# Graph attention, layer 1: exponentials below the block diagonal taken by transposes from those above it, and the mask multiplied in by VectorE

## The diff under test

In layer 1 the unit of key tile k and row block b holds exp(sim), which is symmetric until it is masked. Where k lies below the block diagonal (24 of the 64 units), the change makes no similarities: four transposes on TensorE turn the parts of four tiles kept from earlier blocks, and ScalarE does nothing for such a unit. The other 40 units lose their four mask matmuls. In every unit VectorE has a new pass, `e_masked`, which multiplies by (mask >= 0) into a pair of buffers that `e_hi` and `e_lo` then read. That needs the transposed mask in the key tile's layout: during layer 0 the mask is stored to DRAM, and in the last head its tiles are loaded back with transposing DMAs, each once its tile has been read for the last time; GpSimd waits for them before it clears the diagonal. The similarities run four units ahead instead of three, and 16 tiles of exponentials are kept instead of 8.

```diff
+    mask_dram = nc.dram_tensor("mask_kept", [N, N], BF16).ap()
...
+        INV_LEAD, SIM_LEAD, SCALE_LEAD, EXP_LEAD, E_LEAD = 5, 4, 3, 2, 1
         ESLOTS = 4
-        def exists1(b, t):
-            return not isinstance(b, int) or b * NT + t < UNITS1
-        def slot1(t):
-            return prob[:, 2 + (t % SLOTS1) // 4, (t % 4) * CC:(t % 4 + 1) * CC]
-        def sim_bank(t):
-            return score_ps[:, ((t % 4) // 2 + FIN_SLOT) % 2, (t % 2) * CC:(t % 2 + 1) * CC]
+        def keys_of(n):
+            return n % NT
+        def block_of(n):
+            return n // NT
+        def turned_tile(n):
+            return keys_of(n) // CT < block_of(n)
+        SIMS = [n for n in range(UNITS1) if not turned_tile(n)]
+        def nth_sim(n):
+            return SIMS.index(n) + 1
+        def sources(n):
+            return [(keys_of(n) // CT) * NT + block_of(n) * CT + i for i in range(CT)]
+        def last_use(n):
+            if keys_of(n) // CT == block_of(n):
+                return e_made, n + 1
+            m = (keys_of(n) // CT) * NT + block_of(n) * CT + CT - 1
+            assert n in sources(m)
+            return sim_filled, m + 1
+        def released(n):
+            return n - E_LEAD if keys_of(n) // CT == block_of(n) else last_use(n)[1] - 1 - SIM_LEAD
+        SLOTS1 = 4 * (N // 512)
+        slot_of, former = {}, {}
+        holders = {i: None for i in range(SLOTS1)}
+        for n in SIMS:
+            i = min(holders, key=lambda i: (-NT, i) if holders[i] is None else (released(holders[i]), i))
+            assert holders[i] is None or released(holders[i]) < n - INV_LEAD
+            slot_of[n], former[n], holders[i] = i, holders[i], n
+        def slot1(n):
+            i = slot_of[n]
+            return prob[:, (2 + i // 4) % 4, (i % 4) * CC:(i % 4 + 1) * CC]
+        def sim_bank(n):
+            return score_ps[:, ((n % 4) // 2 + FIN_SLOT) % 2, (n % 2) * CC:(n % 2 + 1) * CC]
+        def kept_e(n):
+            return squares[:, 2 * (n % 2):2 * (n % 2) + 2, :].rearrange("p a d -> p (a d)")
+        def bank_read(n):
+            return (e_made, n + 1) if turned_tile(n) else (sim_scaled, nth_sim(n))
...
+                if 3 <= h < 3 + CHUNKS:
+                    for t in range((h - 3) * CT, (h - 2) * CT):
+                        sp.dma_start(mask_dram[t * P:(t + 1) * P, :], mask[:, t, :]).then_inc(mask_kept, 16)
+            sp.wait_ge(mask_kept, 16 * NT)
+            for t in range(NT):
+                sp.wait_ge(unit_emptied, unit("qk", STEPS - NB + t // QT, (t % QT) * NCH + 1)[1] + 1)
+                sp.dma_start(mask[:, t, :], mask_dram[:, t * P:(t + 1) * P], transpose=True).then_inc(mask_turned[t // CT], 16)
...
+                pool.wait_ge(mask_turned[c], 16 * CT)
...
-            def e_hi(b, t):
-                if not exists1(b, t):
-                    return
-                pool.wait_ge(exped, b * NT + t + 1)
-                if not isinstance(b, int) or b * NT + t >= ESLOTS:
-                    pool.wait_ge(pv1_done, b * NT + t - ESLOTS + 1)
+            for n in range(UNITS1):
+                pool.wait_ge(e_made, n + 1)
+                if n >= ESLOTS:
+                    pool.wait_ge(pv1_done, n - ESLOTS + 1)
                 stand(pool, pool_passed)
-                nc.gpsimd.tensor_scalar(e_hl[:, 0, t % ESLOTS, :], slot1(t), 1.0, 0.0, ALU.mult, ALU.add)\
-                    .then_inc(e_hi_made, 1)
-            e_hi(0, 0)
-            for t in range(4):
-                e_hi(0, t + EXP_LEAD)
-            for b in range(CHUNKS - 1):
-                for t in range(4, NT + 4):
-                    e_hi(b, t + EXP_LEAD)
-            for t in range(4, NT):
-                e_hi(CHUNKS - 1, t + EXP_LEAD)
+                nc.gpsimd.tensor_scalar(e_hl[:, 0, n % ESLOTS, :], kept_e(n), 1.0, 0.0,
+                                        ALU.mult, ALU.add).then_inc(e_hi_made, 1)
...
+            def sims(n):
+                if n >= UNITS1:
                     return
-                n = b * NT + t
-                if not isinstance(b, int) or n >= 4:
-                    pe.wait_ge(sim_scaled, n - 3)
+                if n >= 4:
+                    pe.wait_ge(*bank_read(n - 4))
                 elif n < 2:
                     pe.wait_ge(turned_lo, 4)
-                    pe.wait_ge(diagonal_cleared, NT)
                 else:
                     pe.wait_ge(norm_spread, n + 1)
-                keys, blk = slice((t % NT) * P, (t % NT + 1) * P), b + t // NT
-                terms = [(0, 0, 0), (0, 0, 1), (0, 1, 0), (0, 1, 1), (1, 0, 0), (1, 1, 0)]
-                for m, (a, kt, q) in enumerate(terms):
-                    pe.matmul(sim_bank(t), w_hl[:, a, kt, keys], w_hl[:, q, kt, bass.ds(blk * CC, CC)],
-                              start=(m == 0), stop=False, skip_group_check=True)
-                for i in range(CT):
-                    mm = pe.matmul(sim_bank(t)[:, i * P:(i + 1) * P],
-                                   mask[:, block_rows(blk, i), keys].rearrange("p a m -> p (a m)"), ident16[:],
-                                   start=False, stop=True, skip_group_check=True)
+                if turned_tile(n):
+                    pe.wait_ge(exped, nth_sim(sources(n)[-1]))
+                    part = slice((keys_of(n) % CT) * P, (keys_of(n) % CT + 1) * P)
+                    for i, m in enumerate(sources(n)):
+                        mm = pe.transpose(sim_bank(n)[:, i * P:(i + 1) * P], slot1(m)[:, part], ident[:])
+                else:
+                    keys, block_ = slice(keys_of(n) * P, (keys_of(n) + 1) * P), slice(block_of(n) * CC, (block_of(n) + 1) * CC)
+                    terms = [(0, 0, 0), (0, 0, 1), (0, 1, 0), (0, 1, 1), (1, 0, 0), (1, 1, 0)]
+                    for m, (a, kt, q) in enumerate(terms):
+                        mm = pe.matmul(sim_bank(n), w_hl[:, a, kt, keys], w_hl[:, q, kt, block_],
+                                       start=(m == 0), stop=(m == len(terms) - 1))
                 mm.then_inc(sim_filled, 1)
...
-            sims(0, 0)
-            sims(0, 1)
+            sims(0)
+            sims(1)
             seam(SEAM_END)
-            sims(0, 2)
-            for t in range(4):
-                step1(0, t)
-            for b in range(CHUNKS - 1):
-                for t in range(4, NT + 4):
-                    step1(b, t)
-            for t in range(4, NT - 2):
-                step1(CHUNKS - 1, t)
+            sims(2)
+            sims(3)
+            for n in range(UNITS1 - 2):
+                sims(n + SIM_LEAD)
+                pv1(n)
...
+            def log_norms(n):
+                if n >= UNITS1 or turned_tile(n):
                     return
-                n, tk = b * NT + t, t % NT
-                if not isinstance(b, int) or n >= SLOTS1:
-                    act.wait_ge(e_lo_made, n - SLOTS1 + 1)
-                    stand(act, act_passed)
-                elif n == 0:
+                if n == 0:
                     act.wait_ge(norm_spread, 1)
                     act.wait_ge(wh_made, KT * CHUNKS)
                 elif n == CT:
                     act.wait_ge(norm_spread, CHUNKS)
-                nc.scalar.activation(slot1(t), norm_bc[:, bass.ds((b + t // NT) * CC, CC)], ACT.Ln, bias=eps[:, 0:1],
+                elif slot_of[n] == 8:
+                    act.wait_ge(wh_turned, 2 * CHUNKS)
+                if former[n] is not None:
+                    act.wait_ge(*last_use(former[n]))
+                    stand(act, act_passed)
+                tk = keys_of(n)
+                nc.scalar.activation(slot1(n), norm_bc[:, block_of(n) * CC:(block_of(n) + 1) * CC], ACT.Ln, bias=eps[:, 0:1],
                                      scale=norm_col[:, tk:tk + 1]).then_inc(log_made, 1)
-            def inv_norms(b, t):
-                if exists1(b, t):
-                    act.wait_ge(log_made, b * NT + t + 1)
-                    nc.scalar.activation(slot1(t), slot1(t), ACT.Exp, scale=-1.0).then_inc(inv_norms_made, 1)
-            def exp1(b, t):
-                if exists1(b, t):
-                    act.wait_ge(sim_scaled, b * NT + t + 1)
-                    nc.scalar.activation(slot1(t), slot1(t), ACT.Exp).then_inc(exped, 1)
+            def inv_norms(n):
+                if n < UNITS1 and not turned_tile(n):
+                    act.wait_ge(log_made, nth_sim(n))
+                    nc.scalar.activation(slot1(n), slot1(n), ACT.Exp, scale=-1.0).then_inc(inv_norms_made, 1)
+            def exp1(n):
+                if n < UNITS1 and not turned_tile(n):
+                    act.wait_ge(sim_scaled, nth_sim(n))
+                    nc.scalar.activation(slot1(n), slot1(n), ACT.Exp).then_inc(exped, 1)
...
+            for n in range(INV_LEAD):
+                log_norms(n)
+                inv_norms(n)
+                if n == 1:
                     take_v(3)
-            exp1(0, 0)
-            for t in range(4):
-                step1(0, t)
-            for b in range(CHUNKS - 1):
-                for t in range(4, NT + 4):
```

(219 more changed lines are left out.)

## What the kernel has to compute

```python
# x: 2048 x 256; adj: 2048 x 2048, 0/1, symmetric, ones on its diagonal
def _L1_gnn_ref(h, adj, W):
    Wh = h @ W.T
    norms = jnp.linalg.norm(Wh, axis=1, keepdims=True)
    sim = Wh @ Wh.T / (norms * norms.T + EPS)
    mask = (adj > 0) | jnp.eye(N, dtype=bool)
    alpha = jax.nn.softmax(jnp.where(mask, sim, -jnp.inf), axis=1)
    return alpha @ Wh
x = _layernorm(x + _L0_gnn_ref(x, L0_gnn_x2, L0_gnn_v, adj), axis=-1)   # layer 0: 8 heads of masked attention
x = _layernorm(x + _L1_gnn_ref(x, adj, L1_gnn_W), axis=-1)              # layer 1
```

## Baseline

| what | us |
|---|---|
| median of the runs | 795.07 |
| the profiled execution | 793.97 |
| its span | 792.3 |
| PE busy in the span (96%) | 758.5 |
| DVE busy (73%) | 577.4 |
| ACT busy (77%) | 608.3 |
| POOL busy (21%) | 168.5 |
| last pass of VectorE over layer 0's masked scores starts | 539.5 |
| GpSimd's last clearing of a mask diagonal starts | 576.85 |
| first `e_hi` of layer 1 starts | 590.02 |
| a load of 256 KB of x (queries of one head), from issue to landing | 4.3 |

### One profiled run, no edit

One profiled execution on the slowest core, in us unless ns is written; L12 is line 12 of the kernel. 1 busy time (PEld: TensorE's weight loads), 2 busy tenths in 40 slices (PEclk: granted clock), 3 DMA queues, 4 the chain that ended last, 5 costly groups with the idle time before them and its releaser, 6 DMA issues. The chain is left out here.

```text
span 792.3 us, 17015 instructions
## 1 busy us (share of the span) xinstructions
PE 758.5 (96%) x6552; PEld 602.7 (76%) x6552; DVE 577.4 (73%) x1019; ACT 608.3 (77%) x932; POOL 168.5 (21%) x207
## 2 busy tenths in 40 slices
PE   6879999999999999999999999998869999999996
PEld 4657777878777787878877787876458888888885
DVE  5878888888888888888788888885553463463645
ACT  4749888898888889899889888986596556475561
POOL 4049952001101101100100000134822112122120
PEclk9999999999999999999999999999999999999998
DMA  9974337302402400320220220000000000000000
GB/s 275 295 191 155 108 118 156 62 15 54 82 14 55 81 15 19 87 31 15 55 54 15 55 55 2 1 1 2 0 1 1 2 28 1 1 27 1 23 6 27
DMA packets 61791, 43.30 MB, mean 55 GB/s; under 512 B 51728, under 2 KB 56080, under 8 KB 59664
## 3 DMA queue, kind: packets, MB, share of 16 engines
q1 hardware_dynamic: 59648, 41.95, 21.2%
q10 hardware_dynamic: 2064, 0.26, 0.3%
HBM read 25.43 MB, written 2.10 MB: 35 GB/s over the span
## 5 line engine op out<-in xcount | busy, mean ns | idle before, releaser
L598 PE MATMUL turn_ps<-ident,prob 128*128 128x128 f32 x2048 | 261.8, 274 | 0.4 <-ACT pt L852 0.4
L598 PEld LDWEIGHTS turn_ps<-ident,prob 128*128 128x128 f32 x2048 | 238.0, 142 | 26.6 <-issue 0.8
L844 ACT ACTIVATE prob<-prob,neg_max 128x2048 f32<-128x2048 f32 x128 | 257.6, 2020 | 0.8 <-DVE neg_max L1044 0.8
L852 ACT COPY pt<-turn_ps 128x512 f32<-128x512 f32 x360 | 193.9, 603 | 72.0 <-PE turn_ps L598 71.4
L578 PE MATMUL score_ps<-k_hl,q_hl 128*128 128x512 f32 x512 | 185.1, 443 | 10.2 <-DVE neg_max L1044 5.2
L1044 DVE CUSTOM_DVE_ANT_0 prob<-score_ps,mask,neg_max 128x1024 f32<-128x1024 f32 x128 | 164.3, 1284 | 31.3 <-PE score_ps L578 17.2
L1044 DVE CUSTOM_DVE_ANT_0 prob<-score_ps,mask 128x1024 f32<-128x1024 f32 x128 | 155.7, 1217 | 1.4 <-PE score_ps L578 1.0
L649 PE MATMUL o_ps<-pt,raw_v 128*32 128x256 f32 x2048 | 125.3, 386 | 0.0
L1071 DVE COPY pt<-turn_ps 128x512 f32<-128x512 f32 x152 | 99.5, 685 | 33.5 <-PE turn_ps L598 31.4
L578 PEld LDWEIGHTS score_ps<-k_hl,q_hl 128*128 128x128 f32 x512 | 77.7, 191 | 42.6 <-DVE neg_max L1044 30.3
L649 PEld LDWEIGHTS o_ps<-pt,raw_v 128*32 128x32 f32 x2048 | 60.3, 110 | 56.9 <-issue 24.4
(11 more groups left out here) (124 smaller groups left out, 559.7 us busy)
## 6 DMA issues: line engine op xcount, KB each, us to landing
adj_in<-in_adj SPq DMA_DIRECT2D x12, 1024.0 KB, 6.7
q_hl<-stage SPq DMA_DIRECT2D x56, 128.0 KB, 2.4
k_hl<-stage SPq DMA_DIRECT2D x56, 128.0 KB, 2.5
attn<-in_adj SPq DMA_DIRECT2D x4, 1024.0 KB, 8.9
raw_q<-in_x SPq DMA_DIRECT2D x8, 256.0 KB, 4.3
raw_v<-in_v SPq DMA_DIRECT2D x8, 256.0 KB, 3.5
x_raw<-in_x SPq DMA_DIRECT2D x1, 2048.0 KB, 9.6
raw_k<-in_x SPq DMA_DIRECT2D x7, 256.0 KB, 4.8
```

Of the source, the lines that this page charges most:

```text
L598: mm = pe.transpose(turn_ps[bank_of(s, u)][:, j * P:(j + 1) * P], prob[:, (s % 2) * QT + i, (g * TG + j) * P:(g * TG + j + 1) * P], ident[:])
L844: nc.scalar.activation(prob[:, slot, :], prob[:, slot, :], ACT.Exp, bias=neg_max[:, r, 1:2], scale=-1.0, accum_out=row_sum[:, r:r + 1]).th ...
L852: nc.scalar.copy(pt[:, g * TG:(g + 1) * TG, i * P:(i + 1) * P], turn_ps[bank_of(s, u)][:].rearrange("p (a b) -> p a b", a=TG)).then_inc(ac ...
```

## Timing with the edit

The kernel now needs 3.1% less time.

The changed kernel takes 771.9 us (median; 770.07 to 773.17), the kernel before 796.07 us in the runs beside it: ratio 0.9686, 95% interval 0.9663 to 0.971, some 24 us less. The forecast was 783 us, 773 to 800. In the profiled executions the spans are 770.4 and 792.3 us.

What follows compares the result with a forecast made beforehand. TensorE was taken to bound layer 1 before the change, VectorE to set the pace of turned units after it. 8.4 + 22 - 18 - 1, about 12 us saved, gave 783 us, 8 times in 10 between 773 and 800.

Steps and rivals of the forecast that it cites:

- The mask matmuls, 0.21 us in each unit with similarities, 8.4 us: In layer 1, mask matmuls of 0.21 us leave TensorE in 40 units, saving 8.4 us.
- A turned unit needs about 2.0 us of TensorE: In 24 units, four transposes of at most 0.12 us replace 1.59 us of similarities and mask, leaving about 2.0 us.
- some 35: Layer 1's saving in us counted on TensorE alone, which the prediction did not expect in full.
- VectorE becomes a serial loop of about 2.2 us: Per unit: mask 0.65 us, hand-over to GpSimd 0.21, rounding 0.62, low part 0.65, about 2.2 us.
- All 24 turned units run at this pace: Turned units run at VectorE's 2.2 us against 2.9 for units with similarities, a saving of 22 us over 24.
- Each of three block ends costs its full 6 us because turned units follow: 18 us: VectorE's work at each block end, about 6 us, no longer hides behind TensorE: 18 us given back.
- The longer chain at the start costs 1 us: At the start, the longer chain of steps gives back 1 us.
- TensorE's clock, expected to stay full: TensorE's clock was expected to stay full because its gaps are short.
- The transposing loads, 9 us each in the slow case: In the last head, 16 transposing DMAs at 9 us end 32 us late, giving about 815 us; about 5 each expected.

## Review

### Why the prediction was wrong: it gave 25.7 us back to VectorE, and 13.8 were

The main cause of the outcome: the change takes 40 us of matmuls off TensorE's pace in layer 1, and VectorE, which gets a new mask pass, takes only 13.8 us of it back. Both halves of the change pay. With every tile computed and none turned by transposes, the kernel takes 783.8 us, 12 us less than before; turning 24 of the 64 units brings the other 13. The forecast was 12 us in all, since it had VectorE take back nearly twice as much, 25.7 us on the same count: 18 at the block ends and 7.7 in the turned units. What failed is where in the order of units VectorE sets the pace.

Point by point, with a gap for the time from one unit's products to the next one's, long where similarities stand in it and short where transposes do:

- *The mask matmuls, 0.21 us in each unit with similarities, 8.4 us.* The mechanism was right, the size a little short. A gap between two units' products fell from 3.117 to 2.824 us, by 0.29 us; 35 such gaps give 10.3. The mask matmuls are 0.21 of it; the rest is mostly that the twelve product matmuls now take 1.45 us from their start to that of the similarities (668.26 to 669.71) instead of 1.52.
- *A turned unit needs about 2.0 us of TensorE.* It needs 1.88: four transposes take 0.35 us from the first start to the products' (672.60 to 672.95), not 0.48. Against 3.117 that is 29.7 us over 24 gaps; the whole on TensorE alone is 40 us, where "some 35" stood.
- *VectorE becomes a serial loop of about 2.2 us.* Right: 2.16 us from low part to low part, with an idle wait of 0.87 us for GpSimd in each.
- *All 24 turned units run at this pace.* **This step failed, and so did the next.** TensorE is held to the loop only when VectorE has no lead, that is, when a unit's low part is not finished well before TensorE comes to its products. Similarities and transposes are issued four units ahead of the products, so four of the short gaps stand before each block end, and there VectorE had finished its low parts 4.1 us early after the long gaps of 2.82 us. Over four short gaps that lead shrinks to 1.6 us but is not used up, so 12 of the 24 short gaps cost nothing. The other 12, with 0.28 us each, are 3.4 us; the forecast's 2.2 us in all 24 is 7.7 (24 x (2.2 - 1.88)).
- *Each of three block ends costs its full 6 us because turned units follow: 18 us.* **This is the larger part of the miss.** With VectorE's loop included the ends lost 1.5, 5.3 and 7.0 us, 13.8 in all; without the 3.4 us of the loop it is 10.4, 7.6 less than 18. After the first end every gap is long, as the transposes of the four turned units there had gone through already, and 0.67 us of slack per long gap (2.82 - 2.16) works off the delay. After the second and third end four and eight short gaps follow, and there the picture of the prediction holds: 5.0 us of VectorE work at an end (residual 1.84, row statistics 1.85, normalisation 1.29) and 0.28 us for each short gap, 6.1 and 7.2 us, are nearly what was lost. The 6 us were themselves read too high: of the two 20 us stretches compared, the one with the block end also held the two passes of one more unit (34 passes, 20 of them the end's, against 12). In the kernel before the end's work took 5.3 us.
- *The longer chain at the start costs 1 us.* It cost 2.6: from the first similarities behind the seam to the first products it took 6.98 us against 4.35. About half of that is the clock. TensorE's clock, expected to stay full, did so in the units, but at layer 1's start it was granted 0.50, for some 6.8 us here and for 3.4 before the change. A run with two buffers of high and low parts in place of four, which has the same start, was at 0.50 for 3.4 us too and took 5.68 us there, which leaves 1.3 us for the chain itself.
- *The transposing loads, 9 us each in the slow case.* They land 4.1 us after issue (median; 3.9 to 5.6), nearer to the 5 us that were held likelier; the last was issued at 542.98 and landed at 548.1, some 16 us before GpSimd needed the first (564.40).

Two runs bear out that the 13.8 us are the loop of VectorE and GpSimd meeting the block ends. With the mask applied two units ahead, so that VectorE no longer waits 0.87 us for each rounding, the ends cost 5.7 us in all and the kernel takes 761.9 us. With the row statistics and the normalisation moved nine units behind each end, they cost 7.2 us, but the kernel gains only half of that difference (768.2 us): moved behind the third end, the work falls in front of the last units, which have no similarities to hide it.

What stays open: no run took VectorE's whole lead away before the short gaps. With half of the buffers the lead there was still 2.5 us and three of the four short gaps kept their length. That the lead is what keeps all four short is read from the traces, in which these gaps are 1.84 to 1.89 us while a lead is left, down to 0.26 us, and 2.05 to 2.17 or more once it is down to 0.15. Nor was the mask's part run apart from the change's longer leads and larger store of tiles.

### What to carry to other kernels

When a change makes some units cheaper on the bounding engine, lay the two engines' paces side by side unit by unit, in the order in which each issues them: issue leads move the cheap units away from where the loop index puts them, and buffers filled in the dear units pay for the next cheap ones. Work that one engine does at a block's end is hidden or exposed by what follows it, so price each end by the gaps after it. And where a short loop crosses to another engine and back, start the next unit before waiting for the return: here that alone brought the changed kernel from 771.9 to 761.9 us.

### What the runs showed of the hardware

A transposing load took no longer to land than a plain store of its size. The DMA issues of the changed kernel, to landing:

```profile
mask_kept<-mask SPq DMA_DIRECT2D x16, 512.0 KB, 4.3
...
mask<-mask_kept SPq DMA_TRANSPOSE x16, 4.1
```

The store of a mask tile and the transposing load of one (both 512 KB) take 4.3 and 4.1 us (medians, from issue to landing; no run timed a plain load of this size beside them). The Trainium skill, Advanced Engine Details and Errata, section X-Bar Transpose (TRN2), says that "TRN2 transpose DMAs are as fast as regular DMAs". The trace agrees, with 4.1 against 4.3 us.

TensorE's clock fell in the seam and came back late. Stretches of TensorE in the changed kernel (length, busy us and count, granted clock):

```profile
586.00:588.00 2.00, 0.00 (x0) 1.00 0.00 0
588.00:590.00 2.00, 0.70 (x4) 0.81 0.00 0
590.00:592.00 2.00, 1.87 (x4) 0.50 0.00 0
592.00:594.00 2.00, 2.00 (x6) 0.50 0.00 0
594.00:596.00 2.00, 2.00 (x6) 0.50 0.00 0
596.00:598.00 2.00, 2.00 (x14) 0.98 0.00 0
```

After 4.02 us without work (584.76 to 588.78) the granted clock fell to 0.50, the lower level of 1.2 GHz, and stayed there for some 6.8 us. The 18 similarity matmuls that followed took 7.14 us, 0.40 each, against 0.23 in the later units (1.39 us for six), and the first products, which stand behind them in TensorE's order, waited for them: their low part had been finished 1.1 us earlier. In the kernel before, a gap of 3.45 us left it at half clock for about 3.4 us, six matmuls in 2.61 us. The length of the gap alone does not say how long the lower level lasts: with two buffers of high and low parts the gap was 4.00 us, the half clock lasted 3.4 us, and the same 18 matmuls took 5.36 us.

In the changed kernel's units the clock stayed full through all the short waits (0.50 us for the accumulators, up to 1.00 for a low part). With two buffers it fell once in the units, after waits of 0.70, 1.00, 0.65 and 1.00 us at the third block end: from 732 to 734 us it was granted 0.50.
